# Second attention stage: the outer keys' values with the output weight folded in

### What does this kernel compute?

```python
lat = layernorm(latents, ln_l_w, ln_l_b)
ctx = layernorm(context, ln_c_w, ln_c_b)
q = (lat @ Wq).reshape(b, n, H, D).transpose(0, 2, 1, 3)
k, v = jnp.split(ctx @ Wkv, 2, axis=-1)      # 16 heads of 64
attn = jnp.einsum('bhnd,bhsd->bhns', q, k) * D ** -0.5
attn = jax.nn.softmax(jnp.clip(attn, -11.0, 11.0), axis=-1)
out = jnp.einsum('bhns,bhsd->bhnd', attn, v)
return out.transpose(0, 2, 1, 3).reshape(b, n, H * D) @ Wo + bo
```

### Which lines change?

The value weight and the output weight of each head are multiplied once, at the start of the stage (`w_vo`). The outer keys' values are made from that product, 128 wide for each head instead of 64, by plain f32 matmuls of the 52 outer keys (`vo_step`). The transfers lay them out with eight heads times 16 rows on the partitions (`vo`): 64 transfers of 13 rows of 512 B in a group, in place of 32 transfers of 13 rows of two pieces of 256 B. The outer probabilities are laid out likewise, and their product adds all eight heads at once, straight into the bank of the output (`out_step`), four matmuls for each half of the heads. The outer part of `pv` goes, and so do the split copies of the outer keys. `wo_step` stands after the inner transposes in every quarter. The staging tile and two others now share the space of the raw weights.

```diff
+        rawv2, rawo2 = sb("rawv2", [D, INNER]), sb("rawo2", [128, NP * D])
...
-            ptm, ptl = bsb("b_ptm", [128, 2, QH, S]), bsb("b_ptl", [128, 2, S])
-            v2m, v2l = bsb("b_v2m", [128, 2, NH, HD]), bsb("b_v2l", [128, 2, NH, HD])
-            v_outer = bsb("b_v_outer", [GB * KO, 2, NP, HD])
-            pm, pl = bsb("b_pm", [128, 2, 2, QH, 2, KM]), bsb("b_pl", [128, 2, 2, 2, QH, KL])
-            cto_hi, cto_lo = bsb("b_cto_hi", [D, GB * KO], F32R), bsb("b_cto_lo", [D, GB * KO], F32R)
-            NV = 3
-            V_MOVES = 16 * GB * QH
-            N_PT = 3
+            ptm, ptl = bsb("b_ptm", [128, 2, QH, S]), bsb("b_ptl", [128, GB, S])
+            v2m = bsb("b_v2m", [128, 2, NH, HD])
+
+
+            vo_made, vo = rawv2[:].rearrange("k (c i d) -> k c i d", c=2, d=D), bsb("b_vo", [128, 2, GB, D])
+            pm, pl = bsb("b_pm", [128, 2, 2, QH, 2, KM]), bsb("b_pl", [128, 2, GB, HH, KL])
+            cto = bsb("b_cto", [D, GB * KO])
+
+            wv_t = e[:].rearrange("s z p i b c -> s (z p i b c)")[:, 0:NP * D].rearrange("r (k d) -> r k d", d=D)
+            w_vo = bsb("b_w_vo", [D, NH, D])
+            NV = 6
+            V_MOVES = 16 * GB * HH
+            N_PT = 2
...
-            acc2_sb = bsb("b_acc_sb", [D, W])
-            fn = bsb("b_fn", [128, GB, D])
+
+            acc2_sb = rawo2[:, 0:W]
+            fn = rawo2[:, W:2 * W].rearrange("s (b d) -> s b d", d=D)
...
-                    def move(half, staged, n):
-
-                        sp.wait_ge(staged, n)
+                    def move(half, c):
+
                         for b in range(GB):
+                            made = half * 64 + b * KO
                             for i in range(QH):
-                                to = (b % 2) * 64 + i * KL
-                                sp.dma_start(v2l[to:to + KO, b // 2, half * NP + i:(half + 1) * NP:QH, :],
-                                             v_outer[b * KO:(b + 1) * KO, half, i::QH, :]).then_inc(v_in[half], 16)
+                                to = (c * QH + i) * KL
+                                sp.dma_start(vo[to:to + KO, half, b, :], vo_made[made:made + KO, c, i, :])\
+                                    .then_inc(v_in[half], 16)

                     def group(g, first, last):
-                        move(1, misc2, m_use(g, first, last, "v1") + 1)
-                        if not last:
-                            move(0, vb_ev, 2 * g + 2)
+                        sp.wait_ge(vb_ev, 3 * g + 1)
+                        move(0, 0)
+                        sp.wait_ge(misc2, 2 if first else m_use(g, first, last, "vo") + 1)
+                        move(0, 1)
+                        if not first:
+                            sp.wait_ge(out_mm, 2 * g)
+                        move(1, 0)
+                        move(1, 1)
                         if not first:
                             store(g - 1, m_use(g, first, last, "ff"))

-                    sp.wait_ge(v2l_zeroed, 2)
-                    move(0, misc2, 2)
...
-                    def divide(u, q, begin):
+                    def divide(g, q, u, first, begin):

                         both = e[:, q % 2].rearrange("s p i b c -> s (p i) (b c)")
                         keys = both[:, :, INNER_KEYS].rearrange("s r (b c) -> s r b c", c=KM)
@@ -1023,11 +1036,15 @@
                         pool.wait_ge(inverted, u + 1)
                         if not begin:
                             pool.wait_ge(pt_mm, N_PT * (u - 1))
+                        if not first:
+                            pool.wait_ge(po_mm, 2 * g + q // 2 - 1)
                         pool.tensor_tensor(pm[:, q % 2].rearrange("s p i b c -> s (p i) b c"), keys,
                                            factor.broadcast_to([128, 2 * QH, 2, KM]), ALU.mult).then_inc(p_ready, 1)
                         for b in range(2):
                             keys = both[:, :, KM + C:] if b else both[:, :, 0:KO]
-                            pool.tensor_tensor(pl[:, q % 2, :, b, :, 0:KO], keys.rearrange("s (p i) c -> s p i c", p=2),
+                            to = pl[:, q // 2].rearrange("s (p b) h k -> s p b h k", b=2)
+                            pool.tensor_tensor(to[:, :, b, q % 2 * QH:q % 2 * QH + QH, 0:KO],
+                                               keys.rearrange("s (p i) c -> s p i c", p=2),
                                                factor[:, :, b].rearrange("s (p i) o -> s p i o", p=2)
                                                .broadcast_to([128, 2, QH, KO]), ALU.mult).then_inc(p_ready, 1)
...
-                        if j:
-                            mm = three(PS[:, bank, :], v_keys(hi, j), v_keys(lo, j), wv2_hi[:, c], wv2_lo[:, c])
-                        else:
-                            mm = three(PS[0:GB * KO, bank, :], cto_hi[:], cto_lo[:], wv2_hi[:, c], wv2_lo[:, c])
+                        three(PS[:, bank, :], v_keys(hi, j), v_keys(lo, j), wv2_hi[:, c], wv2_lo[:, c]).then_inc(v2_mm, 1)
+
+                    def vo_step(bank, c):
+
+                        pe.sem_inc(vo_begun, 1)
+                        for half in range(2):
+                            h = half * HH + c * QH
+                            mm = pe.matmul(PS[half * 64:half * 64 + GB * KO, bank, :], cto[:],
+                                           w_vo[:, h:h + QH, :].rearrange("d h m -> d (h m)"), start=True, stop=True)
                         mm.then_inc(v2_mm, 1)
+
+                    def wv_transposes():
+                        for c in range(2):
+                            for k in range(4):
+                                at = (4 * c + k) * 128
+                                mm = pe.transpose(PS[:, P_S + c, k * 128:(k + 1) * 128], rawv2[:, at:at + 128], ident)
+                            mm.then_inc(wvt_mm, 1)
+
+                    def w_products(n):
+
+                        half, r = n // 2, n % 2
+                        pe.wait_ge(wvt_ev, half + 1)
+                        rows = slice(r * HD, (r + 1) * HD)
+                        for k in range(4):
+                            pair = half * 4 + k
+                            mm = pe.matmul(PS[:, W_BANKS[n], k * D:(k + 1) * D], wv_t[rows, pair, :],
+                                           rawo2[rows, pair * D:(pair + 1) * D], start=True, stop=True)
+                        mm.then_inc(wvo_mm, 1)
+
+                    def out_step(half, n, g):
+
+                        pe.wait_ge(po_ev, n)
+                        pe.wait_ge(v_in[half], V_MOVES * (g + 1))
+                        for b in range(GB):
+                            mm = pe.matmul(PS[:, P_ACC, b * S:(b + 1) * S], vo[:, half, b, :], ptl[:, b, :],
+                                           start=False, stop=False)
+                        mm.then_inc(out_mm, 1)
...
-                    def pt_outer(q, v):
+                    def pt_outer(half, v):

                         pe.wait_ge(pt_ev, N_PT * v + 1)
-                        for pair in range(2):
-                            mm = pe.transpose(PS[:, P_PT, pair * S:(pair + 1) * S],
-                                              pl[:, q % 2, pair].rearrange("s b i c -> s (b i c)"), ident)
-                        mm.then_inc(pt_mm, 1)
-
-                    def pv_tiles(q, values, probabilities, begins, ends):
-
+                        for b in range(GB):
+                            mm = pe.transpose(PS[:, P_PT, b * S:(b + 1) * S],
+                                              pl[:, half, b].rearrange("s h k -> s (h k)"), ident)
+                        mm.then_inc(po_mm, 1)
+
+                    def pv_step(q, v):
+
+                        pe.wait_ge(pt_ev, N_PT * v + 2)
+                        pe.sem_inc(pv_begun, 1)
                         for pp in range(2):
                             for pair in range(2):
                                 for r in range(2):
                                     for i in range(2):
                                         mm = pe.matmul(PS[T_HALVES[i], P_S + r, (2 * pp + pair) * S:(2 * pp + pair + 1) * S],
-                                                       values[T_HALVES[r], pair, QH * q + 2 * pp + i, :],
-                                                       probabilities(T_HALVES[r], pair, 2 * pp + i),
-                                                       start=begins and pp + pair == 0, stop=ends and pp + pair == 2)
-                                    if ends and pp + pair == 2:
+                                                       v2m[T_HALVES[r], pair, QH * q + 2 * pp + i, :],
+                                                       ptm[T_HALVES[r], pair, 2 * pp + i, :],
+                                                       start=pp + pair == 0, stop=pp + pair == 2)
+                                    if pp + pair == 2:
                                         mm.then_inc(pv_mm, 1)
-
-                    def pv_step(q, v):
-                        pe.wait_ge(pt_ev, N_PT * v + 2)
```

(214 more changed lines are left out.)

### What did one profiled run look like?

How to read it: one execution, slowest core, us unless ns; L and a number is a source line. 1 busy time by engine, 2 the same in 40 slices (tenths; PEclk the granted TensorE clock), 3 DMA queues, 4 the chain that set the end, 5 groups by cost and what they waited for, 6 DMA issues and landing times. The chain is left out here.

```text
span 1384.0 us, 50872 instructions
## 1 busy us (share of the span) xinstructions
PE 1318.5 (95%) x19853; PEld 1106.2 (80%) x19853; DVE 1050.2 (76%) x2486; ACT 984.5 (71%) x2066; POOL 463.2 (33%) x464
## 2 busy tenths in 40 slices
PE   7999999999999999999869999999999999999995
PEld 6778887887888888888658888888888888888884
DVE  4787777777777777777757878878788887878863
ACT  5777777777777777777547777777777677777762
POOL 2222222222222222222324354443434434434431
PEclk9999999999999999999989999999999999999997
DMA  9200000000000000000000000000000000000000
GB/s 247 75 3 1 0 0 0 0 0 0 0 0 0 0 0 0 0 0 0 2 5 7 6 12 14 13 12 13 5 12 13 14 13 12 6 12 12 13 15 16
DMA packets 43909, 19.24 MB, mean 14 GB/s; under 512 B 21915, under 2 KB 42331, under 8 KB 43867
## 3 DMA queue, kind: packets, MB, share of 16 engines
q1 hardware_dynamic: 43707, 18.61, 5.6%
q10 hardware_dynamic: 160, 0.03, 0.0%
HBM read 11.01 MB, written 4.19 MB: 11 GB/s over the span
## 5 line engine op out<-in xcount | busy, mean ns | idle before, releaser
L733 POOL TENSOR_TENSOR a_fq<-a_e_q,a_r_q 128x512 f32<-128x512 f32 x128 | 164.7, 1287 | 477.3 <-ACT a_e_q L609 477.3
L1026 POOL TENSOR_TENSOR b_pm<-b_e,b_rsum 128x1024 f32<-128x1024 f32 x64 | 122.4, 1913 | 380.1 <-DVE b_rsum L1458 380.1
L606 ACT ACTIVATE a_r_q<-PS 128x512 f32<-128x512 f32 x128 | 76.7, 599 | 156.5 <-PE PS L351 156.5
L771 DVE TENSOR_TENSOR a_am<-PS,causal 128x512 f32<-128x512 f32 x256 | 164.3, 683 | 30.1 <-PE PS L423 30.1
L789 DVE TENSOR_TENSOR a_ot_lo<-PS,a_ot_hi 128x512 fp32r<-128x512 f32 x128 | 88.5, 691 | 98.3 <-ACT a_ot_hi L628 98.2
L431 PEld LDWEIGHTS PS<-a_v,a_am 64*64 64x64 f32 x6144 | 119.6, 135 | 47.4 <-issue 47.3
L431 PE MATMUL PS<-a_v,a_am 64*64 64x65 f32 x6144 | 143.5, 223 | 5.9 <-DVE a_on L784 2.7
L1436 DVE TENSOR_TENSOR b_g_lo<-PS,b_g_hi 128x308 fp32r<-128x308 f32 x256 | 112.2, 475 | 25.8 <-ACT b_g_hi L1276 23.9
L1304 ACT ACTIVATE b_e<-PS 128x308 f32<-128x308 f32 x256 | 105.3, 430 | 33.9 <-PE PS L1058 33.8
L1443 DVE TENSOR_TENSOR b_ot_lo<-PS,b_ot_hi 128x512 fp32r<-128x512 f32 x128 | 82.3, 685 | 56.1 <-ACT b_ot_hi L1276 54.3
L1276 ACT ACTIVATE b_ot_hi<-PS 128x512 fp32r<-128x512 f32 x128 | 69.6, 596 | 73.2 <-PE PS L1164 72.2
(11 more groups left out here) (215 smaller groups left out, 3776.9 us busy)
## 6 DMA issues: line engine op xcount, KB each, us to landing
b_v2l<-b_v_outer SPq DMA_DIRECT2D x512, 6.5 KB
CX<-in_ctx SPq DMA_DIRECT2D x1, 2464.0 KB
out_x<-X SPq DMA_DIRECT2D x16, 128.0 KB, 1.9
out_x<-X SPq DMA_DIRECT2D x32, 64.0 KB, 2.1
X<-in_x SPq DMA_DIRECT2D x2, 768.0 KB, 12.9
rawv<-in_L_attn_Wq SPq DMA_DIRECT2D x1, 512.0 KB, 3.9
rawo<-in_L_attn_Wk SPq DMA_DIRECT2D x1, 512.0 KB, 4.7
CX<-in_L_attn_Wv SPq DMA_DIRECT2D x1, 512.0 KB, 5.3
```

What stands on the lines that cost most here:

```text
L733: pool.tensor_tensor(fq[:, p % 2], e_q[:], r_q[:], ALU.add).then_inc(fq_done, 1)
L771: dve.tensor_tensor(am[:, p % 2, j].rearrange("k (c e) s -> k c e s", e=2), PS[:, B_A + j, :].rearrange("k (c e s) -> k c e s", e=2, s=S), ...
L1026: pool.tensor_tensor(pm[:, q % 2].rearrange("s p i b c -> s (p i) b c"), keys, factor.broadcast_to([128, 2 * QH, 2, KM]), ALU.mult).then_i ...
```

### How long did it take before?

| what | value |
|---|---|
| time, median of 3 runs | 1380.19 us (1380.16 to 1384.66) |
| the profiled execution's own time | 1385.76 us |
| its span, first to last instruction | 1384.0 us |
| mean granted TensorE clock | 0.988 |
| busy: TensorE, VectorE, ScalarE, GpSimd | 95%, 76%, 71%, 33% of the span |
| first transfer of outer values | at 709.5 us |
| transfers of outer values, 6.5 KB each | 512 |
| a store's DMA, issue to landing, median | 1.9 us (128 KB), 2.1 us (64 KB) |

### What was expected?

The prediction took SyncE's queue to bound the kernel: 55 us of issue, about 2 us landing and 0.6 us refill make 57.7 us a group, 16.9 more; over 16 groups +270 us, so 1645 us, range 1560 to 1680 us.

### What happened to the run time?

New time over old: 1.1469, so slower.

The change made the kernel slower: 1586.85 us (median of 4 runs, 1584.35 to 1587.82) against 1382.43 us before; the ratio of the means is 1.1469 (95% interval 1.1427 to 1.151).

A forecast was written before the change was run, and what follows sets the result against it.

The forecast's parts named there:

- The bound moves from TensorE to SyncE's queue: Second stage: TensorE bounds a group at 40.8 us before; with 64 transfers SyncE's queue does, at 57.7 us; slower given 0.87.
- The closed ring: Staging tile: ScalarE may refill it only when all 64 transfers have landed, and the next 64 start only after that refill.
- An issue costs 0.86 us from start to start, 55 us a group: SyncE's queue: sixteen transfers in a row take 13.74 us, 0.86 us each, so sixty-four need 55 us a group.
- the cost follows the number of transfers and not the bytes: SyncE's queue: 13-row transfers hold it 0.83 us and even 64-row stores 0.67 us, so number counts, not bytes.
- Landing (2 us) and refill (0.6 us) come on top: Between blocks of 64 transfers: about 2 us of landing and 0.6 us of refill, added to 55 us of issue.
- The gain on TensorE, 2.5 to 4 us a group: TensorE's removed less added matmuls: saves 2.5 to 4 us a group, some 40 to 60 us in all, if nothing else bounds.
- the split products that made the outer values: TensorE: two sets of three go from each group, at most 6 x 0.45 = 2.7 us saved.
- The outer pv products of a quarter: TensorE: these go; 65.7 us over 62 quarters, 1.06 us each, 4.2 us a group saved.
- the price of a plain f32 matmul of 128 columns: TensorE: sixteen took 1.95 us, 0.12 us each; all added matmuls estimated at 24 x 0.12 = 2.9 us a group.
- Two matmuls of 512 columns: TensorE, new outer values: four plain f32 matmuls of 512 columns added a group, within the estimate 24 x 0.12 = 2.9 us.

### Why was the prediction right, and what was mis-sized?

The main cause: the change doubles the transfers that SyncE issues, from 32 to 64 a group, and each of them, 13 rows, holds SyncE's queue for 0.743 us whether its rows carry 512 B or 64 B. With the stores that is 53.78 us a group, where the group took 40.80 us before and TensorE needs 39.2 us with the change. Sixteen groups of 13.0 us more are 208 us; the kernel got 204 us slower. (In the traces, the thirteen full periods between the first store and the fourteenth make up 169 us of the difference; the rest falls in the first and last groups.) With half of the transfers left out and all else kept it took 1350.95 us; with an eighth of the bytes in each it took 1587.35 us; the kernel before with each of its transfers cut in two took 1707.91 us.

1. *The bound moves from TensorE to SyncE's queue: right.* The page before showed TensorE at 95% and said nothing of the queue in its table of engines. The queue's rows in the timeline did: 32 issues, 0.86 us from start to start, and the stores filled some 30 of 40.8 us. Doubling the number could not fit, and this could be read before anything was built.

2. *The closed ring (the staging tile is refilled only when all transfers from it have landed, and the next transfers wait for the refill): right as the place where it stops the engines.* In each group ScalarE stood some 14 us before the refill (200.8 us in 14 groups) and everything behind it with it. But the ring is not what sets the period, because the queue is full without it.

3. *An issue costs 0.86 us from start to start, 55 us a group: too large by 4.3 us.* The new transfers take 0.743 us each, 0.79 us from start to start, and 50.7 us a group. Two pieces for each row cost more than one: the former transfer, cut in two (13 rows of 256 B each), also took 0.743 us. The prediction took the former cost over although the diff showed that the pieces became one. Its reason, that the cost follows the number of transfers and not the bytes, is half right: an eighth of the bytes cost the same, but with 16 rows in place of 13 an issue took 0.589 us and the kernel 1426.26 us.

4. *Landing (2 us) and refill (0.6 us) come on top: wrong.* The prediction put them between the last transfer of a group and the first of the next. They run beside the issue of the group's stores, and from 812 to 1560 us the queue waits for no refill; the stores and gaps, 3.1 us, are what lies between two blocks, and the prediction had left the stores out of the period. That 2.6 us wrongly added and 3.1 us left out nearly cancel is luck. What is left is the dear issue: it summed 57.7 us for what is 53.78 us, and 3.9 us in 16 groups are 62 us, about what the time came out below 1645 us (58 us).

5. *The gain on TensorE, 2.5 to 4 us a group: too large.* With half of the transfers left out, where TensorE sets the period, a group takes 39.2 us, 1.6 us less than before. Three terms were mis-sized, two of what goes and one of what comes. The largest is the split products that made the outer values, two sets of three a group, put at 2.7 us at most: six times the busy time of one. These times overlap. One set in the timeline before, and the matmul behind it:

```profile
1007.48 0.48 PE L1056 MATMUL PS<-wv_hi,b_cto_hi 128*52 128x512 f32 x1
1007.79 0.39 PE L1057 MATMUL PS<-wv_lo,b_cto_hi 128*52 128x512 f32 x1
1008.02 0.40 PE L1058 MATMUL PS<-wv_hi,b_cto_lo 128*52 128x512 f32 x1
1008.25 0.38 PE L1154 MATMUL PS<-ident,b_pl 128*128 128x128 f32 x2
```

From start to start the set takes 0.77 us, so two sets gave back 1.5 us. The outer pv products of a quarter, put at 1.06 us of busy time, take 0.98 us until the next matmul starts (978.12 to 979.10 us): 3.9 us a group, not 4.2. The term of what comes is the price of a plain f32 matmul of 128 columns. These are the rows of the changed kernel in the timeline: four such matmuls of the output step, two matmuls of 512 columns that make new values, and what follows each:

```profile
980.84 1.16 PE L1130 MATMUL PS<-b_ptl,b_vo 128*128 128x128 f32 x8
981.75 0.48 PE L1073 MATMUL PS<-wv_hi,b_ct_hi 128*128 128x512 f32 x1
```

```profile
960.47 1.07 PE L1103 MATMUL PS<-b_w_vo,b_cto 128*52 128x512 f32 x4
961.47 0.41 PE L1073 MATMUL PS<-b_g_hi,b_lat_hi 128*128 128x308 f32 x1
```

Each matmul of the program stands in the trace as two records here. The prediction read 16 records as 16 matmuls and put 0.12 us on each; four output matmuls took 0.91 us until the next began, 0.23 us each. That makes 1.8 us a group in place of 1.0. Two matmuls of 512 columns took 1.0 us, as estimated, though the price behind that estimate was the same misreading: that it came out is luck. By these rows the sum is 3.9 and 1.5 us saved, 2.0 and 1.8 us added: a gain of 1.6 us, as measured (small waits are left out of it).

With half of the transfers left out the kernel ran at 1350.95 us, and some 11 us of what it gained on the kernel before come from elsewhere: the second stage's first matmuls start at 690 us instead of 701 us. The change takes a wait out of the first stage; whether that is the reason was not tried.

6. *The lower clock is a follower.* The mean granted clock fell from 0.988 to 0.925. Stretches of one group, with busy us of TensorE, weight loads, VectorE, ScalarE and GpSimd and the granted clock (PEclk):

```profile
930.00:945.00 15.00, 14.26 (x145) 12.43 (x143) 14.56 (x40) 12.01 (x28) 7.56 (x8) 1.00 0.04 8
...
962.50:972.40 9.90, 0.09 (x1) 0.00 (x0) 0.00 (x0) 0.55 (x2) 0.00 (x0) 0.71 0.08 21
972.40:977.00 4.60, 4.50 (x16) 4.21 (x17) 3.37 (x15) 3.67 (x10) 0.00 (x0) 0.51 0.14 33
```

TensorE idles for 9.9 us while ScalarE waits, and starts again at half the clock (0.51, that is 1.2 GHz). That makes TensorE's work longer, but this work is not on the path: it ends at about 962.5 us, 8 us before the queue's last transfer of the block is out. With half of the transfers the stop is gone and the mean is 0.989.

The Trainium skill, page "DMA: Bandwidth & Descriptors", section "Issuing engines are not separate DMA queues", says that the sequencer's time to initiate a DMA "is usually small relative to the DMA itself". Here it is not: a block's last transfer had landed 1.3 us after its issue of 0.743 us (970.55 to 971.85 us), and 64 initiations make up 47.6 of 53.78 us, while the DMA engines are 6% busy in such a stretch. The same page of the Trainium skill, section "Rules for kernel authors", advises to join many small transfers into a large one. The runs agree: the kernel before, with 32 transfers of two pieces, took 1381.36 us, and with the same values in 64 transfers of one piece 1707.91 us.

What stays open: why an issue of 16 rows takes 0.589 us and one of 13 rows 0.743 us. The run with 16 rows (1426.26 us, a period of 43.5 us) shows only that it is so.

### What carries over to other kernels?

Count the DMA issues in a loop and multiply by what one takes in the queue's rows of the timeline; a queue that the page's table of engines does not list can be 75% full, as here, and have no room for twice the number. Here 1.6 us a group saved on TensorE were lost to 32 more issues of 0.74 us. Read a price of TensorE from start to start, not from busy times, which overlap, and count the matmuls in the program, not the records. Where values must be spread over partitions, the number of transfers, then pieces for each row and the number of rows, are to be weighed before the arithmetic.

### What did the runs show of the hardware?

- The issue of one transfer between tiles took SyncE's queue 0.743 us with 13 rows of one piece, whether of 512, 256 or 64 B; 0.827 us with 13 rows of two pieces; 0.589 us with 16 rows of one piece (0.507 at least). A store of 128 rows of two pieces took 0.41 us. 16 rows were cheaper than 13, and a store of 128 rows than one of 64 (0.68 us); a rule for other shapes was not measured.
- Two plain f32 matmuls of 512 columns, with 52 stationary columns each and results in different halves of the partitions, took 1.0 us together.
